# A language-model tower on eight cores: last out_proj with its high parts first, and the second linear's low part, its sum and the third bias on GpSimd

## Chip, cores and metric

One Trainium2 chip, all 8 cores. Every core runs the same program on its own four sequences of 512 tokens, with all the weights. The metric is the device time of the slowest core, in microseconds.

## What is computed

```python
h = table[words] * keep_mask[words]                       # 32 x 512 tokens, 256 channels
# mixer
n = layernorm(h)
u, res = split(n @ in_proj_w.T, [512, 256])
u = causal_conv1d(u, conv_w, taps=4) + conv_b             # per channel
g = u * sigmoid(softplus(u @ dt_proj_w.T + dt_proj_b))
s_t = 0.9 * s_(t-1) + 0.1 * g_t                           # scan over the sequence
h = h + (s @ out_proj_w.T + res)
# ffn: one linear, both operands rounded to an fp6 grid in blocks of 32 with a scale each
n = layernorm(h)
xd, wd = mx_quantize_dequantize(n), mx_quantize_dequantize(ffn_weight)
h = h + (xd @ wd.T + ffn_bias)
```

## The kernel before

Each core takes its sequences one after the other (numbered 0 to 3; LAST is 3) through the same stages, and the stages of neighbouring sequences overlap. Nothing is scheduled by a planner: the order of the instructions on each engine is written out by hand as a list of calls at the end of that engine's block, and semaphores join the engines. Each engine works its list in order, so a wait holds all that is behind it.

A matmul in full precision is done with parts of fp32r: an operand is split into a high part (a rounded copy, made on ScalarE) and a low part (the rest, a subtraction on GpSimd or VectorE), and three products are summed: high x high, high x low weight, low x high weight. So `g` becomes `g_hi` (`last_split_g`, L646, on ScalarE) and `g_lo` (L423, on GpSimd).

The scan runs on the out_proj's result, as both are linear: out_proj on TensorE into PSUM, scan on VectorE into `scanned`, then TensorE transposes it back to rows (`merge`), adds the residual product, and VectorE adds `h` (`add_h`, L965) and takes the moments (L981 to L1004). GpSimd turns them into rstd and nmr (L441), ScalarE normalises (`normalise2`, L651), VectorE finds the block maxima, scales, rounds to the grid and dequantises into `xd` (L1007 to L1039).

The last sequence is worked in two halves of 256 tokens up to the merge, and in three parts (`LAST_PARTS`, L48) behind it. Its out_proj, `last_out_proj(half)` (L1361), goes through the two output tiles d and, in each, the four channel tiles k with all three products of one k in a row; `g_hi` and `g_lo` come in pairs of k.

The linear of the sequences differs by sequence:

- 0 and 1: `xd` is turned by DMA through HBM into `xT`. ScalarE makes the high part (`split_xT`, L668), VectorE the low part (`split_xT`, L1048), TensorE multiplies into PSUM (`linear`, L1450), VectorE adds the result to `h2` (`add_linear`, L1053). The bias is added to `h2` beforehand on GpSimd (`add_bias`, L451). SP stores.
- 2: TensorE transposes `xd` (`transpose_xd`, L1238), ScalarE copies it from PSUM (`copy_xT`, L672), TensorE multiplies in full fp32 (`last_linear`, L1483). The bias comes as products of a row of -1 with the bias in two parts (`bias_rows`, L1469), ahead of the linear in the same PSUM bank. ScalarE copies the result (`copy_linear`, L677), GpSimd adds it (`add_copy`, L457), ScalarE's queue stores.
- LAST: as 2, with bias rows, but VectorE adds each part and SP stores it.

The second sequence's linear (`linear(1)`) and the third's share the PSUM tile `psZ`, so the third's bias rows wait until the second's sum is made (`result_ready`, 2).

The orders of before around the change:

```python
# GpSimd
last_split_g(1, 0); last_split_g(1, 1); last_inverse_root2(0); last_inverse_root2(1); add_copy(0); add_copy(1)
# ScalarE
last_split_g(1, 1); split_xT(1); normalise2(2); normalise2(LAST, 0); copy_xT(2, 0); copy_xT(2, 1)
# VectorE
scan(LAST, 0, 0); scan(LAST, 1, 0); split_xT(1); add_h(LAST, 0)   # ... round_to_grid(2), scans, dequantise(2)
add_linear(1); block_max(LAST, 0); add_h(LAST, 1)
# TensorE
last_out_proj(1); last_residual(1); linear(1); last_merge(1); transpose_xd(2, 0); transpose_xd(2, 1)
bias_rows(2, 0); bias_rows(2, 1); last_linear(2, 0); last_linear(2, 1)
```

Of the kernel before, what the change touches and what calls it, by code (L numbers as in the profile page):

```python
# [52 lines left out]
def lm_tower_kernel(nc, x, table, in_wT, small, dt_wT, out_wT, ffn_w, ffn_b, out):  # L53
# [15 lines left out]
    with ExitStack() as ctx:  # L69
# [6 lines left out]
        def sem(name):  # L76
            return ctx.enter_context(nc.semaphore(name))
# [64 lines left out]
        def to_blocks(n):  # L142
# [54 lines left out]
        amax_ready, bscale_ready, brecip_ready, q_ready, xd_ready, xd_turned = (  # L197
            sem(n) for n in ("amax_ready", "bscale_ready", "brecip_ready", "q_ready", "xd_ready", "xd_turned"))
        xT_hi_ready, xT_lo_ready, xT_copied = (sem(n) for n in ("xT_hi_ready", "xT_lo_ready", "xT_copied"))
        bias_added, linear_psum, half_linear_psum, linear_copied, copy_added, result_ready = (  # L200
            sem(n) for n in ("bias_added", "linear_psum", "half_linear_psum", "linear_copied", "copy_added", "result_ready"))
        stored = sems("stored", 2)
# [11 lines left out]
        def half_span(half):  # L214
            return slice(half * C // 2, (half + 1) * C // 2)
# [76 lines left out]
        @block.sync  # L292
        def _(sp):

            sp.dma_start(ids[:], x).then_inc(ids_loaded, 16)
            for k in range(KD):
                sp.dma_start(in_stage[:, k, :], in_wT[k * P:(k + 1) * P]).then_inc(in_loaded[k], 16)
            for half in range(2):

                sp.wait_ge(first_gathered[2 if half == 0 else C - 1], 16)  # L300
                for k in range(M)[half_span(half)]:
                    sp.dma_start(dt_stage[:, k, :], dt_wT[k * P:(k + 1) * P]).then_inc(dt_loaded[half], 16)
            sp.wait_ge(gathered[1][1], 16 * C // 2)
            sp.dma_start(ow_stage[:], out_wT.rearrange("(k p) o -> p k o", p=P)).then_inc(ow_loaded, 16)
            sp.dma_start(fw, ffn_w.rearrange("(t p) k -> p t k", p=P)).then_inc(ffn_loaded, 16)
            sp.dma_start(bias[:], ffn_b.partition_broadcast(P)).then_inc(bias_loaded, 16)

            def load_blocks(to, turned, loaded):

                for q in range(QUARTERS):  # L310
                    blocks = turned.rearrange("(a j) (q n) -> q j a n", a=QUARTERS, q=QUARTERS)[q]
                    sp.dma_start(to[q * BLOCK:(q + 1) * BLOCK, :].rearrange("j (a n) -> j a n", a=QUARTERS),
                                 blocks).then_inc(loaded, 16)

            def reorder_n():
                sp.wait_ge(n_turned, 1)
                sp.dma_start(turned_n, n_blocks).then_inc(n_written, 16)
                sp.wait_ge(n_written, 16)
                load_blocks(nT, turned_n, nT_loaded)

            def reorder_x(s):
                sp.wait_ge(x_written, 16 * (s + 1))
                if s > 0:
                    sp.wait_ge(xT_lo_ready, s)
                load_blocks(xT, turned_x, xT_loaded)

            def store(s, chunks=slice(0, C)):
                sp.dma_start(out_rows[s][:, chunks], h2_of(s)[:, chunks]).then_inc(stored[s % 2], 16)


            reorder_n()
            reorder_x(0)
            sp.wait_ge(result_ready, 1)
            store(0)

            reorder_x(1)
            sp.wait_ge(result_ready, 2)
            store(1)

            for part in range(len(LAST_PARTS)):  # L340
                sp.wait_ge(result_ready, 3 + part)
                store(LAST, span(part))
            sp.wait_ge(stored[0], 16 * (NSEQ // 2 - 1 + 2))
            sp.wait_ge(stored[1], 16 * (NSEQ // 2 - 1 + len(LAST_PARTS)))

        @block.gpsimd
        def _(pool):
# [103 lines left out]
            def add_bias(s):  # L451
# [2 lines left out]
                pool.tensor_tensor(h2[:, s % 2], h2[:, s % 2], bias[:].unsqueeze(1).to_broadcast([P, C, D]),  # L454
                                   ALU.add).then_inc(bias_added, 1)

            def add_copy(half):  # L457
                h2_half = h2[:, 0, half_span(half)]
                pool.wait_ge(linear_copied, half + 1)
                if half == 0:  # L460

                    pool.wait_ge(xd_ready, nth(LAST, len(LAST_PARTS) - 1))
                pool.tensor_tensor(h2_half, h2_half, linear_copy[:, half_span(half)], ALU.add).then_inc(copy_added, 1)
# [60 lines left out]
            inverse_root2(2)  # L524
            last_split_g(1, 0)
            last_split_g(1, 1)
            last_inverse_root2(0)
            last_inverse_root2(1)

            add_copy(0)  # L530
# [3 lines left out]
        def _(act):  # L534
# [137 lines left out]
            def copy_xT(s, turn):  # L672
                t = slice(turned_chunks(s, turn).start * P, turned_chunks(s, turn).stop * P)
                act.wait_ge(xd_turned, turned_before(s, turn) + 1)
                act.activation(last_xT(s)[:, :, t], xd_psum(s, turn), ACT.Copy).then_inc(xT_copied, 1)

            def copy_linear(half):  # L677

                cs = half_span(half)
                if half == 0:  # L680
                    act.wait_ge(half_linear_psum, 1)
                else:
                    act.wait_ge(linear_psum, 3)
                act.activation(linear_copy[:, cs], linear_result(2)[:, cs], ACT.Copy).then_inc(linear_copied, 1)
# [107 lines left out]
            last_tanh(1, 1)  # L792
            last_split_g(1, 0)
            last_split_g(1, 1)
            split_xT(1)
            normalise2(2)
            normalise2(LAST, 0)
            copy_xT(2, 0)
            copy_xT(2, 1)
            normalise2(LAST, 1)  # L800
# [10 lines left out]
        def _(dve):  # L811
# [343 lines left out]
            last_gate(1, 1)  # L1155
            scan(LAST, 0, 0)
            scan(LAST, 1, 0)
            split_xT(1)
            add_h(LAST, 0)
            statistics2(LAST, 0)  # L1160
            last_variance2(0)
# [1 line left out]
            block_scale(2)  # L1163
            inverse_scale(2)
            round_to_grid(2)
            scan(LAST, 0, 1)
            scan(LAST, 1, 1)
            dequantise(2)
            add_linear(1)

            block_max(LAST, 0)
            add_h(LAST, 1)
            statistics2(LAST, 1)
            last_variance2(1)
            block_scale(3, 0)
            inverse_scale(3, 0)
            round_to_grid(3, 0)
            dequantise(3, 0)
            block_max(3, 1)
# [14 lines left out]
        def _(pe):  # L1194
# [166 lines left out]
            def last_out_proj(half):  # L1361

                t = half_tokens(half)
                if half == 0:
                    psU_convolved(LAST)
                for d in range(KD):
                    o = slice(d * P, (d + 1) * P)
                    for k in range(M):
                        if d == 0 and k % 2 == 0:
                            pe.wait_ge(g_hi_ready[k + 1], nth(LAST, half))  # L1370
                        to = y_psum_tile(LAST, d, half)
                        pe.matmul(to, ow_hi[:, k, o], g_hi[:, k, t], start=(d == 0 and k == 0), stop=False)
                        pe.matmul(to, ow_lo[:, k, o], g_hi[:, k, t], start=False, stop=False)
                        if d == 0 and k % 2 == 0:
                            pe.wait_ge(g_lo_ready[k + 1], nth(LAST, half))
                        ins = pe.matmul(to, ow_hi[:, k, o], g_lo[:, k, t], start=False,
                                        stop=(d == KD - 1 and k == M - 1))
                ins.then_inc(y_psum[1], 1)

            def out_proj_k(s, d, k):  # L1380
# [87 lines left out]

            def bias_rows(s, part):  # L1469

                if s == 2:
                    pe.wait_ge(result_ready, 2)
                elif part == 2:
                    pe.wait_ge(scan_ready[0], nth(LAST, 0))
                    pe.wait_ge(scan_ready[1], nth(LAST, 0))
                else:
                    pe.wait_ge(h2_ready[part], nth(LAST))
                first, last = (half_span(part) if s == 2 else span(part)).start, (half_span(part) if s == 2 else span(part)).stop
                for c in range(first, last):
                    to = linear_result(s)[:, c] if s == 2 else linear_result(s, part)[:, c - first]  # L1480
                    pe.matmul(to, minus_ones[:], bias_split[:], start=(c == first), stop=False)

            def last_linear(s, turn, only=None):  # L1483

# [6 lines left out]
                for c in chunks if only is None else chunks[only:only + 1]:  # L1491
                    for k in range(KD):
                        ins = pe.matmul(to[:, c - first_chunk, :], last_xT(s)[:, k, c * P:(c + 1) * P], ffn_T[:, k, :],  # L1493
                                        start=False, stop=(c == bank_chunks[-1] and k == KD - 1))
                if s == 2 and turn == 0:
                    ins.then_inc(half_linear_psum, 1)
                elif c == bank_chunks[-1]:
# [72 lines left out]
            last_out_proj(1)  # L1570
            last_residual(1)
            linear(1)
            last_merge(1)
            transpose_xd(2, 0)
            transpose_xd(2, 1)
            pe.wait_ge(bias_split_ready, 1)
            bias_rows(2, 0)
            bias_rows(2, 1)
            last_linear(2, 0)
            last_linear(2, 1)  # L1580
            transpose_xd(LAST, 0)
            bias_rows(LAST, 0)
            bias_rows(LAST, 1)
            bias_rows(LAST, 2)
# [50 lines left out]
```

## Time and profile before

| | |
|---|---|
| median of 3 runs | 149.65 us (149.6 to 149.68) |
| the profiled execution | 150.39 us |
| its span on the slowest core (core 4) | 148.6 us |
| spans of the other cores | 146.4 to 148.1 us |
| granted TensorE clock, all cores | 0.997 to 1.000 of full |
| busy share of the span | PE 90%, weight loads 78%, DVE 83%, GpSimd 60%, ACT 56% |
| chain that ended last, by engine | PE 67%, DVE 17%, DMA 4%, GpSimd 4%, issue 3%, ACT 2% |

A span runs from the first to the last instruction of the core. A group of rows names the view it comes from; all times are microseconds from the span's start. In the rows PE is TensorE, DVE is VectorE, ACT is ScalarE, POOL is GpSimd; L1003 is line 1003 of the kernel. Behind a row stands, in brackets, how long the engine had been idle and what ended that.

### The profile page before, as it was taken

The page shows a single profiled execution, that of the slowest core. Times are in us where ns is not written, and L with a number is a line of the kernel's source. Part 1 is how long each engine was busy: PE and PEld are TensorE (multiplying, and loading weights), DVE is VectorE, ACT ScalarE, POOL GpSimd, SP SyncE. Part 2 cuts the span into 40 slices and gives each one's busy share as a digit, 9 for nine tenths or more (in the row PEclk, how much of TensorE's full clock was granted, in tenths as well). Part 3 has the DMA queues.
Part 4 walks back from the last instruction along what each step waited for, and adds up shares of the span by engine and source line. Part 5 has one row for each costly group of instructions (what it writes and reads, how often), then busy time and mean ns, then how long its engine had stood idle before and what let it go on. Part 6 is the DMA issues. An engine that isn't in the chain of part 4 may idle for free.

```text
span 148.6 us, 2196 instructions; the slowest of 8 cores (146.4 to 148.6 us)
## 1 busy us (share of the span) xinstructions
PE 134.0 (90%) x768; PEld 115.7 (78%) x768; DVE 123.3 (83%) x207; ACT 83.4 (56%) x162; POOL 88.7 (60%) x102
## 2 busy tenths in 40 slices
PE   0088988999999999999999999999999989999990
PEld 0086977866888799888879888888999989987770
DVE  0156599999799998999999977899999798999951
ACT  3255479287899854489980368952230769022530
POOL 5753837957979975929992649949044197200260
PEclk9999999999999999999999999999999999999999
DMA  4858226401400013000003543000302500003007
GB/s 39 245 124 216 76 83 172 77 0 40 106 2 2 0 40 106 0 0 0 0 4 141 156 155 113 0 4 2 139 0 123 145 21 0 0 0 132 15 21 262
DMA packets 7195, 10.26 MB, mean 69 GB/s; under 512 B 1040, under 2 KB 5520, under 8 KB 7184
## 3 DMA queue, kind: packets, MB, share of 16 engines
q1 hardware_dynamic: 5440, 6.43, 15.3%
q0 software_dynamic: 768, 2.11, 5.6%
q10 hardware_dynamic: 976, 1.59, 2.8%
q8 instruction: 6, 0.10, 0.3%
q14 instruction: 5, 0.04, 0.1%
HBM read 6.45 MB, written 3.67 MB: 68 GB/s over the span
## 4 chain that ended last, share of the span: by engine, by line
PE 67%; DVE 17%; DMA 4%; POOL 4%; issue 3%; ACT 2%; DVEq 0%; ACTq 0%; POOLq 0%
DVE u L932 6%; PE psT L1390 4%; PE psT L1393 4%; PE psT L1389 4%; PE psU L1294 3%; PE psU L1301 3%; PE psU L1295 3%; DMA rows<-table,ids 3%; PE psZ L1324 3%; PE psZ L1318 3%; PE psT L1324 3%; PE psT L1318 3%; PE psT L1319 3%; PE psZ L1319 3%; PE psZ L1493 2%
## 5 line engine op out<-in xcount | busy, mean ns | idle before, releaser
L414 POOL TENSOR_TENSOR u_lo<-u,u_hi 128x512 fp32r<-128x512 f32 x16 | 21.6, 1362 | 16.1 <-ACT u_hi L625 15.6
L932 DVE SCALAR_TENSOR_TENSOR u<-psU,smalls,u 128x511 f32<-128x511 f32 (+2 forms) x36 | 25.8, 744 | 1.4 <-ACT u L618 0.8
L365 POOL DMA_INDIRECT rows<-table,ids x16 | 17.3, 1078 | 5.6 <-issue 4.0
L420 POOL TENSOR_TENSOR g_lo<-g,g_hi 128x512 fp32r<-128x512 f32 x12 | 16.8, 1414 | 3.5 <-ACT g_hi L636 3.3
L625 ACT ACTIVATE u_hi<-u 128x512 fp32r<-128x512 f32 x16 | 10.0, 630 | 11.7 <-DVE u L932 11.7
L618 ACT ACTIVATE u<-psU,smalls 128x512 f32<-128x512 f32 x12 | 9.2, 774 | 5.3 <-PE psU L1301 4.6
L1199 PE MATMUL psZ<-ident 128*128 128x128 f32 x20 | 4.8, 428 | 7.9 <-DMA rows<-table,ids 7.9
L1318 PE MATMUL psZ<-u_hi,dt_hi 128*128 128x512 f32 x24 | 9.7, 404 | 1.2 <-ACT u_hi L625 1.2
L1199 PEld LDWEIGHTS psZ<-ident 128*128 128x128 f32 x20 | 4.5, 332 | 7.8 <-issue 7.8
L1318 PE MATMUL psT<-u_hi,dt_hi 128*128 128x512 f32 x24 | 9.6, 400 | 0.0
L1389 PE MATMUL psT<-g_hi,ow_hi 128*128 128x512 f32 x24 | 9.6, 399 | 0.0
L1409 PE MATMUL psO<-in_hi,nT_hi 128*128 128x256 f32 x32 | 9.5, 298 | 0.0
L1390 PE MATMUL psT<-g_hi,ow_lo 128*128 128x512 f32 x24 | 9.5, 396 | 0.0
L1393 PE MATMUL psT<-g_lo,ow_hi 128*128 128x512 f32 x24 | 9.5, 396 | 0.0
L1319 PE MATMUL psZ<-u_hi,dt_lo 128*128 128x512 f32 x24 | 9.5, 396 | 0.0
L1319 PE MATMUL psT<-u_hi,dt_lo 128*128 128x512 f32 x24 | 9.5, 396 | 0.0
L577 ACT ACTIVATE n<-rows,nmr,rstd 128x256 f32<-128x256 f32 x14 | 7.4, 591 | 3.3 <-POOL nmr L407 3.1
L561 ACT ACTIVATE rows<-rows 128x256 f32<-128x256 f32 x16 | 7.8, 502 | 2.6 <-DMA rows<-table,ids 2.6
L932 DVE SCALAR_TENSOR_TENSOR u<-psO,smalls,u 128x511 f32<-128x511 f32 (+2 forms) x12 | 8.7, 743 | 0.5 <-ACT u L618 0.2
L1410 PE MATMUL psO<-in_lo,nT_hi 128*128 128x256 f32 x32 | 9.0, 283 | 0.0
L1411 PE MATMUL psO<-in_hi,nT_lo 128*128 128x256 f32 x32 | 9.0, 281 | 0.0
L1324 PE MATMUL psT<-u_lo,dt_hi 128*128 128x512 f32 x24 | 8.5, 397 | 0.0
(207 smaller groups left out, 440.8 us busy)
## 6 DMA issues: line engine op xcount, KB each, us to landing
dt_stage<-dt_wT SPq DMA_DIRECT2D x4, 256.0 KB, 3.4
turned_x<-linear_copy ACTq DMA_DIRECT2D x2, 512.0 KB, 3.0
xT<-turned_x SPq DMA_DIRECT2D x8, 128.0 KB, 3.0
out<-h SPq DMA_DIRECT2D x2, 512.0 KB, 3.7
g<-in_wT SPq DMA_DIRECT2D x2, 384.0 KB, 5.3
ow_stage<-out_wT SPq DMA_DIRECT2D x1, 512.0 KB, 4.7
turned_n<-xT SPq DMA_DIRECT2D x1, 512.0 KB, 2.9
xT<-turned_n SPq DMA_DIRECT2D x4, 128.0 KB, 3.0
```

The source lines that it names most:

```text
L365: pool.indirect_dma_start(out=rows[:, s, c, :], out_offset=None, in_=table, in_offset=at).then_inc(done, 16)
L414: pool.tensor_tensor(u_lo[:, m, :], u[:, m, :], f32(u_hi[:, m, :]), ALU.subtract).then_inc(u_lo_ready[m], 1)
L420: pool.tensor_tensor(g_lo[:, m, :], g[:, m, :], f32(g_hi[:, m, :]), ALU.subtract).then_inc(g_lo_ready[m], 1)
L625: act.activation(u_hi[:, m, :], u[:, m, :], ACT.Copy).then_inc(u_hi_ready[m], 1)
L932: dve.scalar_tensor_tensor(u[:, m, back:T], u_psum_tile(s, m)[:, 0:T - back], conv_w[:, m, TAPS - 1 - back:TAPS - back], u[:, m, back:T], ...
L1318: pe.matmul(z_psum_tile(m), dt_hi[:, k, o], u_hi[:, k, :], start=(k == 0), stop=False)
L1319: pe.matmul(z_psum_tile(m), dt_lo[:, k, o], u_hi[:, k, :], start=False, stop=False)
L1324: ins = pe.matmul(z_psum_tile(m), dt_hi[:, k, m * P:(m + 1) * P], u_lo[:, k, :], start=False, stop=(k == M - 1))
L1389: pe.matmul(psT[:, d, :], ow_hi[:, k, o], g_hi[:, k, :], start=(k == 0), stop=False)
L1390: pe.matmul(psT[:, d, :], ow_lo[:, k, o], g_hi[:, k, :], start=False, stop=False)
L1393: ins = pe.matmul(psT[:, d, :], ow_hi[:, k, o], g_lo[:, k, :], start=False, stop=(k == M - 1))
L1409: pe.matmul(psO[:, c, :], nT_hi[:, s % 2, k, t], in_hi[:, k, RES], start=(start and k == 0), stop=False)
```

## The change

- `last_out_proj`: the products of both output tiles with `g_hi` come first, pair of k by pair of k, and then all products with `g_lo`.
- Second linear: the low part of `xT` moves from VectorE to GpSimd (`second_xT_lo`). Its result is copied from PSUM by ScalarE (`copy_second`) and added on GpSimd (`add_second`) instead of being added on VectorE. SP's store of the second sequence and ScalarE's `copy_linear` wait for that sum.
- Third linear: its bias is added on GpSimd (`add_bias(2)`), the bias rows go, and its first product opens the PSUM bank. It waits for the copy of the second's result.
- Order: on TensorE the third sequence's transposes go ahead of `last_merge(1)`; on VectorE `dequantise(2)` goes ahead of the last two scans, and the first part's scale ahead of `add_h(LAST, 1)`; on ScalarE `normalise2(2)` goes ahead of `split_xT(1)`.

```diff
# SyncE
-            sp.wait_ge(result_ready, 2)
+            sp.wait_ge(second_added, 1)
             store(1)
...
# GpSimd
+            def second_xT_lo():
+                pool.wait_ge(xT_hi_ready, 2)
+                pool.tensor_tensor(by_token(xT_lo[:]), xT_by_token, f32(by_token(xT_hi[:])),
+                                   ALU.subtract).then_inc(xT_lo_ready, 1)
+
+            def add_second():
+                pool.wait_ge(second_copied, 1)
+                pool.tensor_tensor(h2[:, 1], h2[:, 1], linear_copy[:], ALU.add).then_inc(second_added, 1)
...
             last_split_g(1, 1)
+            second_xT_lo()
             last_inverse_root2(0)
+            add_bias(2)
+            add_second()
             last_inverse_root2(1)
...
# ScalarE
+            def copy_second():
+                act.wait_ge(linear_psum, 2)
+                act.activation(linear_copy[:], psZ_chunks, ACT.Copy).then_inc(second_copied, 1)
+
             def copy_linear(half):
                 cs = half_span(half)
+                act.wait_ge(second_added, 1)
...
             last_split_g(1, 1)
+            normalise2(2)
             split_xT(1)
-            normalise2(2)
             normalise2(LAST, 0)
+            copy_second()
             copy_xT(2, 0)
...
# VectorE
             scan(LAST, 1, 0)
-            split_xT(1)
             add_h(LAST, 0)
...
             round_to_grid(2)
+            dequantise(2)
             scan(LAST, 0, 1)
             scan(LAST, 1, 1)
-            dequantise(2)
-            add_linear(1)
 
             block_max(LAST, 0)
+            block_scale(3, 0)
+            inverse_scale(3, 0)
             add_h(LAST, 1)
             statistics2(LAST, 1)
             last_variance2(1)
-            block_scale(3, 0)
-            inverse_scale(3, 0)
             round_to_grid(3, 0)
...
# TensorE, last_out_proj
+                to = [y_psum_tile(LAST, d, half) for d in range(KD)]
+                for pair in range(2):
+                    pe.wait_ge(g_hi_ready[2 * pair + 1], nth(LAST, half))
+                    for d in range(KD):
+                        o = slice(d * P, (d + 1) * P)
+                        for k in range(M)[pair_of(pair)]:
+                            pe.matmul(to[d], ow_hi[:, k, o], g_hi[:, k, t], start=(d == 0 and k == 0), stop=False)
+                            pe.matmul(to[d], ow_lo[:, k, o], g_hi[:, k, t], start=False, stop=False)
+                for pair in range(2):
+                    pe.wait_ge(g_lo_ready[2 * pair + 1], nth(LAST, half))
+                    for d in range(KD):
+                        for k in range(M)[pair_of(pair)]:
+                            ins = pe.matmul(to[d], ow_hi[:, k, d * P:(d + 1) * P], g_lo[:, k, t], start=False,
+                                            stop=(d == KD - 1 and k == M - 1))
...
# TensorE, order
             linear(1)
-            last_merge(1)
             transpose_xd(2, 0)
             transpose_xd(2, 1)
-            pe.wait_ge(bias_split_ready, 1)
-            bias_rows(2, 0)
-            bias_rows(2, 1)
+            last_merge(1)
+            pe.wait_ge(second_copied, 1)
             last_linear(2, 0)
             last_linear(2, 1)
             transpose_xd(LAST, 0)
+            pe.wait_ge(bias_split_ready, 1)
             bias_rows(LAST, 0)
```

## Rows read from the trace of the kernel before

**Rows 1.** Chain that ended last, in order of time: start, us, what.
```profile
124.46 1.97 DVE xT_lo L1050
```

**Rows 2.** Instructions in order of time, VectorE, 71 to 105 us: start, us, what.
```profile
71.88 0.52 DVE L1015 TENSOR_SCALAR bscale<-amax 128x32 f32<-128x32 f32 x1
...
88.92 1.22 DVE L918 TENSOR_TENSOR nT_lo<-xT,nT_hi 128x1024 fp32r<-128x1024 f32 x1
...
104.19 0.18 DVE L1015 TENSOR_SCALAR bscale<-amax 128x32 f32<-128x32 f32 x1
```

**Rows 3.** Instructions in order of time, GpSimd, 69 to 91 us.
```profile
69.95 2.41 POOL L454 TENSOR_TENSOR h<-h,bias 128x1024 f32<-128x1024 f32 x1 [0.36 <-ACT n L661]
...
88.97 1.22 POOL L439 TENSOR_TENSOR nmr<-nm,rstd 128x4 f32<-128x4 f32 x1
```

**Rows 4.** Instructions in order of time, TensorE, 119 to 140 us.
```profile
119.43 0.28 PE L1372 MATMUL psU<-g_hi,ow_hi 128*128 128x256 f32 x1
...
122.99 0.28 PE L1409 MATMUL psO<-in_hi,nT_hi 128*128 128x256 f32 x1
...
124.43 1.05 PE L1445 MATMUL psO<-ident,scanned 128*128 128x128 f32 x8
...
129.62 0.28 PE L1463 MATMUL psZ<-ffn_hi,xT_hi 128*128 128x256 f32 x1
...
132.50 1.05 PE L1445 MATMUL psO<-ident,scanned 128*128 128x128 f32 x8
133.89 1.09 PE L1248 MATMUL psT<-ident,xd 128*128 128x128 f32 x8 [0.34 <-DVE xd L1038]
...
135.75 3.72 PE L1493 MATMUL psZ<-ffn_T,xT 128*128 128x256 f32 x16
139.44 0.66 PE L1248 MATMUL psT<-ident,xd 128*128 128x128 f32 x4
```

**Rows 5.** Instructions in order of time, VectorE, 123 to 140 us.
```profile
123.19 1.26 DVE L961 TENSOR_TENSOR_SCAN scanned<-decay,psU 128x256 f32<-128x256 f32 x2 [0.79 <-PE psU L1376]
...
126.35 0.67 DVE L970 TENSOR_TENSOR dt_stage<-rows,psO 128x512 f32<-128x512 f32 x1
...
128.20 0.17 DVE L1003 TENSOR_SCALAR nm<-mv 128x2 f32<-128x2 f32 x1
...
130.20 1.23 DVE L1028 SCALAR_TENSOR_TENSOR q<-n,brecip 128x1024 fp8e4<-128x1024 f32 x1
131.34 1.38 DVE L961 TENSOR_TENSOR_SCAN scanned<-decay,scanned,psU 128x256 f32<-128x256 f32 x2
132.63 1.20 DVE L1038 SCALAR_TENSOR_TENSOR xd<-q,bscale 128x1024 f32<-128x1024 fp8e4 x1
133.75 1.21 DVE L1058 TENSOR_TENSOR h<-h,psZ 128x1024 f32<-128x1024 f32 x1
...
138.69 0.69 DVE L1038 SCALAR_TENSOR_TENSOR xd<-q,bscale 128x512 f32<-128x512 fp8e4 x1
139.31 0.42 DVE L1009 TENSOR_REDUCE amax<-n 128x8 f32<-128x256 f32 x1
```

**Rows 6.** Instructions in order of time, ScalarE, 122 to 140 us.
```profile
122.97 1.04 ACT L670 ACTIVATE xT_hi<-xT 128x1024 fp32r<-128x1024 f32 x1
123.92 2.06 ACT L661 ACTIVATE n<-h,nmr,rstd 128x256 f32<-128x256 f32 x4
131.52 1.10 ACT L661 ACTIVATE n<-dt_stage,nmr,rstd 128x256 f32<-128x256 f32 x2 [5.53 <-DVE q L1028]
...
138.68 1.09 ACT L661 ACTIVATE n<-dt_stage,nmr,rstd 128x256 f32<-128x256 f32 x2 [3.01 <-POOL nmr L448]
```

**Rows 7.** Instructions in order of time, GpSimd, 122 to 130 us.
```profile
122.66 0.20 POOL L439 TENSOR_TENSOR nmr<-nm,rstd 128x4 f32<-128x4 f32 x1
122.81 2.54 POOL L426 TENSOR_TENSOR g_lo<-g,g_hi 128x512 fp32r<-128x512 f32 x2
128.52 0.70 POOL L446 TENSOR_TENSOR rstd<-ve,neg_half 128x2 f32<-128x2 f32 x1 [3.17 <-DVE ve L1004]
```

More of the change, by code:

```diff
@@ L199, in lm_tower_kernel @@
         xT_hi_ready, xT_lo_ready, xT_copied = (sem(n) for n in ("xT_hi_ready", "xT_lo_ready", "xT_copied"))
+        second_copied, second_added = sem("second_copied"), sem("second_added")
         bias_added, linear_psum, half_linear_psum, linear_copied, copy_added, result_ready = (
@@ L336, in _ @@
             reorder_x(1)
-            sp.wait_ge(result_ready, 2)
+            sp.wait_ge(second_added, 1)
             store(1)
             for part in range(len(LAST_PARTS)):
-                sp.wait_ge(result_ready, 3 + part)
+                sp.wait_ge(result_ready, 2 + part)
                 store(LAST, span(part))
@@ L1365, in last_out_proj @@
                     psU_convolved(LAST)
[L1366 to L1377, printed above, removed]
+                to = [y_psum_tile(LAST, d, half) for d in range(KD)]
[12 more added lines that the diff above has]
+                                            stop=(d == KD - 1 and k == M - 1))
                 ins.then_inc(y_psum[1], 1)
@@ L1469, in bias_rows @@
             def bias_rows(s, part):
-                if s == 2:
-                    pe.wait_ge(result_ready, 2)
-                elif part == 2:
+                if part == 2:
                     pe.wait_ge(scan_ready[0], nth(LAST, 0))
@@ L1477, in bias_rows @@
                     pe.wait_ge(h2_ready[part], nth(LAST))
[L1478 to L1481, printed above, removed]
+                for c in range(span(part).stop - span(part).start):
+                    pe.matmul(linear_result(s, part)[:, c], minus_ones[:], bias_split[:], start=(c == 0), stop=False)
             def last_linear(s, turn, only=None):
@@ L1493, in last_linear @@
                         ins = pe.matmul(to[:, c - first_chunk, :], last_xT(s)[:, k, c * P:(c + 1) * P], ffn_T[:, k, :],
-                                        start=False, stop=(c == bank_chunks[-1] and k == KD - 1))
+                                        start=(s == 2 and c == bank_chunks[0] and k == 0), stop=(c == bank_chunks[-1] and k == KD - 1))
                 if s == 2 and turn == 0:
```

## The prediction

> **What bounds the kernel now.** I read the chain that ended last first, in order of time, for the stretch behind 119 us, because the change touches nothing ahead of it; then the instructions of TensorE, VectorE, ScalarE and GpSimd in order of time for the same stretch. In the chain the reader is to see two kinds of links: TensorE's own products (the third sequence's linear, 3.72 us [rows 4]) and, ahead of them, a stretch of about 10 us that is nearly all VectorE. It opens with the second linear's low part, 1.97 us [rows 1]. VectorE has next to no idle time there, TensorE waits for it at the third sequence's transposes (0.34 us idle [rows 4]), and the page's slices show GpSimd nearly empty. So work taken from VectorE is worth its full length, as long as VectorE isn't held up by where that work goes. That last condition decides this case.
>
> The profiled execution took 150.39 us: a span of 148.6 and 1.79 around it. The median of the runs shown is 149.65, which is 0.74 lower. I work in shifts against the trace and add the last shift to the median. All times below are places in the trace of before.
>
> **Two engines and one way to the data.** Before the parts are costed, two pairs of rows. A VectorE scale of 128x32 (L1015) takes 0.18 us, but 0.52 where it starts at 71.88 [rows 2]: GpSimd's bias addition runs from 69.95 for 2.41, that is to 72.36, and the scale ends at 72.40 [rows 2, 3]. The other way round, GpSimd's nmr (normally 0.20 us) took 1.22 from 88.97 and so ended with VectorE's subtraction of two SBUF tiles, 88.92 to 90.14 [rows 2, 3]. A GpSimd operation on two SBUF tiles and such a VectorE operation exclude each other for their whole length; the one that started first finishes. The reduction, the statistics, the scan and the additions with a PSUM operand show no such wait. The Trainium skill says the same (SBUF — State Buffer, "Who interferes with whom": the pair that VectorE shares with GpSimd is an exclusive lock, taken by copies and tensor_scalar in a two-port mode and by operations with two SBUF inputs). By this rule, which the rows above bear out, an offload to GpSimd is no free work for VectorE; without the rule the sum would be the gain of the second rival below.
>
> **Part 1, last out_proj with all high parts first.** Before, half 0 runs from 119.43 to 122.99 [rows 4]; linear(1) has as many products of the same size and takes 2.88, from 129.62 to 132.50 [rows 4], so 0.7 is the wait for the low part. With 16 high products first (1.9) the low parts are there in time: the 0.7 goes. The scans start at 122.5 instead of 123.19 [rows 5], residual and merge end 0.7 earlier.
>
> **Part 2, the second low part leaves VectorE.** VectorE saves 1.97 [rows 1]. add_h then waits for the merge instead (124.43 + 1.05 - 0.7 [rows 4]) and starts at 124.80, not 126.35 [rows 5]; its last moment instructions, nm and ve (128x2), come up at 124.80 + 1.85 = 126.66. GpSimd: ScalarE now normalises the third sequence first, from 122.97 (nmr is ready at 122.86 [rows 7]), 2.06 long, then makes the high part, 1.04 [rows 6]: 125.97. GpSimd subtracts from 126.05. The trace has no 128x1024 subtraction on GpSimd; the nearest row is the bias addition of the same size, 2.41 [rows 3], and the other end is two low parts of 128x512 back to back, 2.54 [rows 7]. I take 2.45: to 128.50. So nm, due at 126.66, meets an operation that began 0.6 earlier and is held until 128.50. The trace shows scales of 128x32 held, none of 128x2; I take the nearer row, held, and keep the free case as a rival. nm stood at 128.20 before [rows 5]: **+0.30**, and parts 1 and 2 have brought nothing. TensorE's linear(1), which starts at about 128.9 (129.62 - 0.7 [rows 4]), has its operand in time; if the subtraction took 0.4 more, it would begin to wait.
>
> **Part 3, third bias on GpSimd.** Behind ve GpSimd makes rstd (0.32 behind nm's start, 0.70 long) and nmr as before; its next operation starts 0.15 behind nmr [rows 5, 7]. So the bias addition starts at about 129.61, for 2.41: to 132.02. VectorE's block_max (about 1.2) runs unhindered, but block_scale (128x32, the very kind that was held) comes up at 129.77, 0.16 too late, and waits until 132.02. Round follows 0.45 behind it, at 132.48 (before 130.20 [rows 5]): **+2.28**. Had block_scale come first, round itself would be held to 132.02: still +1.8. dequantise now follows round directly, at 133.81, where it followed the two scans at 132.63 [rows 5]: +1.18, with xd at 135.01.
>
> **Part 4, rows turned ahead of the last merge; bias rows gone.** TensorE is through linear(1) at 131.8 (2.88 long [rows 4]) and idles for 3.3 us. Transposes at 135.07 (133.89 before), 1.0 long; then the merge, which waits for the second scan: scans 134.93 to 136.31 (1.38 [rows 5]), merge through at 136.9. It takes the place of the bias rows. last_linear(2) starts at 136.9 instead of 135.75 and ends at 140.6 [rows 4]: **+1.15**. The new wait for second_copied holds the rest of TensorE's queue, but ends before: ScalarE's queue has normalise2 of the last sequence ahead of the copy, which waits for round; 0.09 behind round it runs 1.10 [rows 6], the copy (1.04, as another 128x1024) ends at 135.85.
>
> **Part 5, second sum on GpSimd.** VectorE saves 1.21 [rows 5]. GpSimd adds from 135.93, 2.41 long: to 138.34. VectorE, behind scans and block_max, brings block_scale(3,0) at 136.83: held to 138.34, 1.5 us, and add_h queues behind it, though it could have run. add_h at 138.68, nm at 140.53, round(3,0) at 140.62, its dequantise 141.41 to 142.10, before 138.69 to 139.38 [rows 5]: **+2.72**, and 1.5 behind the time when TensorE is free for it. On GpSimd nmr meets that dequantise and waits for its end; normalise2 starts at 142.3 (138.68 [rows 6]), and the last parts' block_max at 142.95 (139.31 [rows 5]): +3.6, of which TensorE's own products in the tail cover some tenths. The end moves by 2.7 to 3.6.
>
> SP's store of the second sequence moves behind the sum, to 138.4; the stores of the last parts come 6 us later, so the queue is free. ScalarE's copy_linear waits for second_added at 138.4, which has passed.
>
> **Sum.** +0.30 (nm) + 1.98 (round) - 1.10 (dequantise) = +1.18; + 1.54 (second hold) = +2.72; + 0.3 of the 0.9 by which the last block_max falls further behind = +3.0. On the profiled execution 153.4, on the median **152.65**; with either end of the bounds above, 52.2 to 53.4 over 100.
>
> **Rivals.**
> - One hold only. If the second sum meets no held instruction (VectorE ahead or behind by more than I think), +1.15 on TensorE remains with some tenths of the tail: 150.8 to 151.7. The rows speak against it, since the sum and block_scale(3,0) overlap by 1.5 us.
> - Free passage, faster. If 128x2 instructions are not held, or GpSimd's subtraction starts after 126.75, nm and ve pass at 126.66, block_scale is held only to 128.50, round runs from 129.0 and dequantise from 130.3, both ahead of the bias addition, which must now wait for them. TensorE finds its rows turned-ready at 131.8 and starts last_linear(2) at 133.75, 2.0 early; the sum on GpSimd (to 136.4) then holds the last nm, normalise2 comes 0.4 early, and with the cover of the tail the end moves by 0.75: 148.9. It decides from 0.1 us at nm. For it: no row of 128x2 being held, and the margin of 0.6 us is made of four engines' times. Against it: every scale that met a long GpSimd operation was held. The Trainium skill (Vector Engine (DVE) Microarchitecture Reference, "Performance modes") says that one-source operations with two elements run in the two-port mode; no row of before shows it, and by it this rival is the unlikely one.
> - A slower TensorE clock. The idle 3.3 us has no counterpart behind the first stage in before, where the granted clock stays at full (2.4 GHz). If it fell to the lower level for the 5.5 us of products behind, they would take up to twice as long; half of that is 155.5. No row of before shows the clock falling, so it is small.
> - The change gives nothing: holds and savings cancel, 149.4 to 149.9.
>
> **How the numbers follow.** Forecast 0.54, one hold 0.16, free passage 0.18, clock 0.08, cancelled 0.04. The likeliest gives 152.6; its own range is 152.1 to 153.4. The range of 8 in 10 goes from free passage at its better end (148.7) to the forecast's end with some tenths more (154.0); the clock is left out. About 0.2% is what a measurement of this kernel can tell from no change. Faster 0.18, same 0.04, slower 0.78.
>
> **What would show it.** Right: nm (L1003's first) or ve with over 1 us where it took 0.17, ending with GpSimd's subtraction; block_scale of the third sequence with about 2.3 us; block_scale of the last one's first part with about 1.5; TensorE idle ahead of the third transposes for about 3 us. Part 1 is right if the out_proj of half 0 takes 2.9 and the scan starts 0.7 early. Wrong: nm at 0.17 while GpSimd subtracts, or round ahead of the bias addition; a GpSimd subtraction of much over 2.6 us would make linear(1) the next wait and the time longer still.

## The result, and the profile of the changed kernel

The changed kernel takes 153.36 us (153.06 to 153.41), the kernel before 149.65 (149.6 to 149.68): a ratio of 1.0243, interval 1.022 to 1.0266, slower. The forecast was 152.65, its range 148.7 to 154.0. The profiled execution took 153.41 with a span of 151.6 on core 4; before, also on core 4, these were 150.39 and 148.6. So the traces lie 3.0 apart, as forecast, and the medians 3.7. One further run of each kernel (163.75 and 160.94 us; in the first, two cores showed a granted clock of 0.84) is in a slower state and left out, as are such runs of the experiments.

VectorE of the changed kernel in order of time, core 4 (start us, us, engine, line, operation, out<-in; L1022 is nm, L1034 a block scale, L1047 round, L1057 dequantise, L1077 the last addition):

```profile
122.50 1.26 DVE L980 TENSOR_TENSOR_SCAN scanned<-decay,psU 128x256 f32<-128x256 f32 x2
...
126.68 1.80 DVE L1022 TENSOR_SCALAR nm<-mv 128x2 f32<-128x2 f32 x1
128.40 0.15 DVE L1023 TENSOR_SCALAR ve<-mv 128x2 f32<-128x2 f32 x1
...
129.71 2.27 DVE L1034 TENSOR_SCALAR bscale<-amax 128x32 f32<-128x32 f32 x1
...
132.41 1.22 DVE L1047 SCALAR_TENSOR_TENSOR q<-n,brecip 128x1024 fp8e4<-128x1024 f32 x1
133.74 1.23 DVE L1057 SCALAR_TENSOR_TENSOR xd<-q,bscale 128x1024 f32<-128x1024 fp8e4 x1
...
136.87 1.32 DVE L1034 TENSOR_SCALAR bscale<-amax 128x16 f32<-128x16 f32 x1
...
141.06 0.69 DVE L1057 SCALAR_TENSOR_TENSOR xd<-q,bscale 128x512 f32<-128x512 fp8e4 x1
...
147.86 0.42 DVE L1077 TENSOR_TENSOR dt_stage<-dt_stage,psU 128x256 f32<-128x256 f32 x1 [0.44 <-PE psU L1508]
```

GpSimd of the same core:

```profile
126.08 2.38 POOL L460 TENSOR_TENSOR xT_lo<-xT,xT_hi 128x1024 fp32r<-128x1024 f32 x1 [0.74 <-ACT xT_hi L683]
...
129.56 2.39 POOL L455 TENSOR_TENSOR h<-h,bias 128x1024 f32<-128x1024 f32 x1
135.81 2.35 POOL L465 TENSOR_TENSOR h<-h,linear_copy 128x1024 f32<-128x1024 f32 x1 [3.86 <-ACT linear_copy L692]
140.44 1.08 POOL L447 TENSOR_TENSOR rstd<-ve,neg_half 128x2 f32<-128x2 f32 x1 [2.29 <-DVE ve L1023]
```

Lay the two lists over each other: nm, of two elements, takes 1.80 where it took 0.17 [rows 5] and ends with the subtraction (128.46); the third sequence's scale takes 2.27 and ends with the bias addition (131.95); the last sequence's scale takes 1.32 and ends with the sum (138.16). Behind them, round starts at 132.41 (130.20 [rows 5]), dequantise at 133.74 (132.63), the last sequence's dequantise at 141.06 (138.69). The scans start 0.69 earlier than in [rows 5], and that 0.69 is gone at nm.

TensorE of the same core:

```profile
135.02 1.09 PE L1265 MATMUL psT<-ident,xd 128*128 128x128 f32 x8 [3.06 <-DVE xd L1057]
135.95 1.83 PE L1464 MATMUL psO<-ident,scanned 128*128 128x128 f32 x8
137.57 4.55 PE L1508 MATMUL psZ<-ffn_T,xT 128*128 128x256 f32 x16
141.96 0.60 PE L1265 MATMUL psT<-ident,xd 128*128 128x128 f32 x4
```

The 3.06 us of idle were forecast. What stands behind them was not: the merge takes 1.83 (1.05 in [rows 4]) and the third linear 4.55 (3.72). Stretches of core 4 and core 1 (us, busy time of PE, PEld, DVE, ACT and POOL, then PEclk, DMA share, GB/s):

```profile
136.00:141.00 5.00, 5.00 (x21) 4.46 (x21) 4.78 (x12) 0.80 (x2) 2.71 (x2) 0.66 0.30 105
```

```profile
141.00:146.00 5.00, 4.65 (x17) 3.75 (x17) 2.93 (x10) 2.11 (x5) 2.49 (x2) 0.66 0.00 0
```

TensorE was granted 0.66 of full speed here, a mix of its two levels; in the kernel before it kept 0.997 to 1.000. On core 4 the slow stretch lies under a wait: the third linear ends at about 142, and the last rows come from VectorE at 141.75. On core 1 it lies later, in the last sequence's own products, where nothing covers it. TensorE of core 1:

```profile
141.42 2.07 PE L1508 MATMUL psO<-ffn_T,xT 128*128 128x256 f32 x4 [0.35 <-ACT xT L688]
...
143.72 1.55 PE L1508 MATMUL psO<-ffn_T,xT 128*128 128x256 f32 x4
```

On core 4 these two groups take 1.13 and 1.03.

One measure makes the kernels comparable, since cores reach this stage up to 2.4 us apart: the **tail**, from the start of VectorE's first scan of the last sequence to the start of its last addition (on core 4 here 147.86 - 122.50 = 25.36). Before, it is 21.60 to 21.81 on all eight cores. The scans start earlier with the new out_proj: counted from its first product, by 0.69 to 0.75 on cores 0 to 4 and by 0.87 to 1.18 on cores 5 to 7. So the shift of a core is its tail's growth less that. The values fall into two clusters in several kernels. Mostly the second holds the cores on which products of the last sequence ran slow. In e1 four cores of the first cluster (24.84 to 25.06) have some of these too, and only core 6 (24.26) has none. On core 2 of the changed kernel it is the stretch before (transposes, merge and third linear 1.97, 1.91 and 4.73) that ran slow throughout; e4's two cores are told of below.

| kernel | tail of most cores, us | of the others |
|---|---|---|
| before | 21.60 to 21.81 | |
| changed | 25.36 to 25.66 | 26.07, 26.83 (cores 2, 1) |
| e1 | 24.26 to 25.06 | 26.02 to 26.46 (3 cores) |
| e2 | 25.28 to 25.65 | 26.87 (1) |
| e3 | 23.99 to 24.54 | 25.29 to 25.53 (3) |
| e4 | 21.31 to 21.60 | 22.56, 22.83 (cores 5, 1) |
| e5 | 21.90 to 22.17 | |
| e7 | 24.71 to 25.12 | 26.25 (1) |
| e8 | 25.30 to 25.58 | 26.86 to 26.98 (3) |
| e9, e9_again | 20.97 to 21.07 | |
| e10 | 23.48 to 23.58 | 25.07 to 25.24 (3) |
| e11 | 25.46 to 25.80 | |

### The profile page after: what moved, and what is told of

Read it like the earlier page. It is cut to its first block, busy times and chain, and to the rows that moved or that the text cites. A ratio compares the mean times of both kernels' runs of the same rounds, so it can differ in the third digit from the quotient of the medians.

```text
span 151.6 us, 2193 instructions; the slowest of 8 cores (149.7 to 151.6 us)
## 1 busy us (share of the span) xinstructions
PE 134.7 (89%) x764; PEld 116.7 (77%) x764; DVE 125.2 (83%) x205; ACT 84.1 (56%) x163; POOL 95.3 (63%) x105
## 4 chain that ended last, share of the span: by engine, by line
PE 65%; DVE 20%; DMA 4%; POOL 3%; issue 3%; ACT 2%; DVEq 0%; ACTq 0%
DVE u L951 6%; PE psT L1409 4%; PE psT L1412 4%; PE psT L1408 4%; PE psU L1311 3%; PE psU L1318 3%; PE psU L1312 3%; PE psZ L1341 3%; DMA rows<-table,ids 3%; PE psT L1341 2%; PE psZ L1335 2%; PE psT L1336 2%; PE psZ L1336 2%; PE psT L1335 2%; DVE bscale L1034 2%
## 5 line engine op out<-in xcount | busy, mean ns | idle before, releaser
L674 ACT ACTIVATE n<-dt_stage,nmr,rstd 128x256 f32<-128x256 f32 x4 | 2.2, 594 | 12.8 <-DVE q L1047 7.7
```

## The experiments

Theory throughout: VectorE's small instructions with a scalar (nm and the scales) are held by whichever long GpSimd operation is under way, and these holds are the loss. Each kernel is compared with runs of the kernel before on the same chip (149.85 us for e1 to e4, 150.35 for e5 to e9, 149.85 for the rest).

**e1_bias_late: the third bias out of the way of the third scale.**

```diff
-            add_bias(2)
             last_inverse_root2(1)
+            add_bias(2)
+            pool.wait_ge(bias_added, 3)
```

> The changed kernel with the third bias moved on GpSimd behind the last rstd and nmr, where GpSimd idles; all else stays. Theory, GpSimd's long operations hold VectorE: the third's block_scale takes 0.2 us instead of 2.27, round comes about 2.1 us earlier, nm stays held (1.8), and the second sum starts earlier with it and holds the last part's block_scale still by about 1.3; the tail gives some of it back: 150.2 to 151.2 us, about 2.7 less than the changed kernel. Rival, the time went into TensorE's order or its clock: the bias costs nothing where it is, and the time stays at 153.1 to 153.6.

Measured 152.42 (151.92 to 152.97), ratio 1.018 [1.0113, 1.0247]: 0.9 under the changed kernel, with intervals that overlap, and above the expected 150.2 to 151.2. VectorE, core 0:

```profile
128.51 0.18 DVE L1035 TENSOR_SCALAR bscale<-amax 128x32 f32<-128x32 f32 x1
...
139.65 1.23 DVE L1035 TENSOR_SCALAR bscale<-amax 128x8 f32<-128x8 f32 x1
```

The third scale is free (0.18 instead of 2.27): this hold came from the bias addition. But the bias addition, now at 138.49 for 2.36, makes a scale of the last parts take 1.23 instead of 0.17, and on seven of the eight cores the clock fell in the tail, which on three of them costs some 2 us against core 6. The next stretch of core 0 stands at the lower of TensorE's two levels, 0.50:

```profile
140.00:143.00 3.00, 2.71 (x7) 1.82 (x8) 2.90 (x9) 1.11 (x3) 0.85 (x1) 0.50 0.00 0
```

**e2_sum_vector: the second sum back on VectorE.**

```diff
-            add_second()                 # GpSimd; ScalarE's copy_second() goes too
...
+            add_linear(1)                # VectorE, behind the last scans
```

> The changed kernel with the second linear's sum back on VectorE, between the last scans and block_max; low part and third bias stay on GpSimd. Theory, holds: VectorE pays 1.13 us for the sum and is spared the hold of 1.32 at the last sequence's first block_scale, so nothing is gained or lost: 153.0 to 153.6 us. Rival, the sum's hold is a loss by itself that goes with it: 1.3 less than the changed kernel, about 152.0.

Measured 153.12 (152.92 to 153.56), ratio 1.0221 [1.016, 1.0282]: as the theory had it. The last sequence's scale is free (0.17 for 1.32), but the sum costs VectorE 1.19. The rival's 152.0 lies under the interval. The offload of this sum had gained nothing: one hold bought one addition.

**e3_low_vector: the second low part back on VectorE.**

```diff
-            second_xT_lo()               # GpSimd
...
-            normalise2(2)                # ScalarE
             split_xT(1)
+            normalise2(2)
...
+            split_xT(1)                  # VectorE, behind scan(LAST, 1, 0)
```

> The changed kernel with the second low part back on VectorE, and ScalarE's high part back ahead of the third's normalise; bias and sum stay on GpSimd. Theory, holds: VectorE pays about 1.05 us for the low part while it would wait for the merge anyway, nm is no longer held (0.17 instead of 1.80) and comes at about 127.0 instead of 128.4; the third bias still holds block_scale by about 2.3, and all behind is 1.3 early: 151.8 to 152.4 us. Rival, the low part was worth its length on VectorE and GpSimd's holds are not the cause: the time rises by 1 us or more, to 154.4.

Measured 152.18 (151.91 to 152.26), ratio 1.0157 [1.0079, 1.0235], inside the expectation. nm takes 0.17 again. The third scale still waits 2.26 for the bias addition, which comes earlier with it: the holds are of one kind, and each comes wherever the two engines overlap.

**e4_outproj_only: the kernel before with the new `last_out_proj` alone** (the diff of that function in the change).

> The kernel before with the new order of last_out_proj alone. Theory A, a waiting VectorE operation goes ahead of GpSimd's next one: the scans end 0.7 us earlier, the low part on VectorE now asks while GpSimd's first g_lo of the second half runs and goes in between the two (124.1 to 125.2), add_h comes about 1.2 us earlier and the end with it: 148.4 to 148.9 us. Theory B, GpSimd's back-to-back operations keep VectorE out until both are done (125.35 as before): nothing is gained, 149.5 to 149.8.

Measured 149.49 (148.13 to 149.9), ratio 0.9958 [0.9922, 0.9993]: by the ratio 0.6 less, with an interval from 0.1 to 1.2, which can't tell a part of the 0.7 from the whole. The median lies at the edge of theory B's range, but the traces show theory A on six of the eight cores: VectorE's subtraction goes in between the two `g_lo`, and their tails are 0.1 to 0.4 shorter. GpSimd, then VectorE, core 2 (the pair takes 2.53 there in the kernel before):

```profile
121.42 3.53 POOL L426 TENSOR_TENSOR g_lo<-g,g_hi 128x512 fp32r<-128x512 f32 x2
```

```profile
122.43 1.37 DVE L1050 TENSOR_TENSOR xT_lo<-xT,xT_hi 128x1024 fp32r<-128x1024 f32 x1 [0.27 <-ACT xT_hi L670]
```

Cores 1 and 5 miss that gap, and their tails are 1.0 longer. The slowest core of this execution is core 1; ScalarE and VectorE:

```profile
122.37 1.06 ACT L670 ACTIVATE xT_hi<-xT 128x1024 fp32r<-128x1024 f32 x1 [1.51 <-DMA xT<-turned_x]
```

```profile
123.46 2.00 DVE L1050 TENSOR_TENSOR xT_lo<-xT,xT_hi 128x1024 fp32r<-128x1024 f32 x1 [1.01 <-ACT xT_hi L670]
```

The turned rows of the second sequence arrive by DMA 1.51 us after ScalarE is ready for them, so the high part is late, VectorE idles 1.01 for it and then meets GpSimd's second `g_lo`. Neither expectation had this wait. On core 5 the high part is late as well (0.37 idle), without a wait for the DMA in its rows.

**e5_quarters: all three GpSimd operations stay there, each cut in four of 128x256**, as here:

```diff
-                pool.tensor_tensor(h2[:, 1], h2[:, 1], linear_copy[:], ALU.add).then_inc(second_added, 1)
+                for c in range(C):
+                    ins = pool.tensor_tensor(h2[:, 1, c], h2[:, 1, c], linear_copy[:, c], ALU.add)
+                ins.then_inc(second_added, 1)
```

> The changed kernel with GpSimd's three long operations (low part, third bias, second sum) each cut into four of 128x256; places and orders stay. Theory, exclusion lasts for one instruction and a waiting VectorE operation goes ahead of GpSimd's next: no hold is longer than about 0.7 us, nm and ve may each meet one, round comes at about 129.4 in the profiled core's times instead of 132.4, and 2 us go: 150.3 to 151.8 us. Rival, GpSimd keeps the way to the data over back-to-back instructions: holds of 1.8, 2.3 and 1.3 us as before the cut, 153 to 154.

Measured 149.27 (148.62 to 149.96), ratio 0.9942 [0.9908, 0.9976]: faster than the kernel before, and better than the theory's range. VectorE, then GpSimd, core 3:

```profile
125.50 0.17 DVE L1032 TENSOR_SCALAR nm<-mv 128x2 f32<-128x2 f32 x1
...
126.89 0.18 DVE L1044 TENSOR_SCALAR bscale<-amax 128x32 f32<-128x32 f32 x1
...
132.09 0.21 DVE L1044 TENSOR_SCALAR bscale<-amax 128x16 f32<-128x16 f32 x1
```

```profile
124.90 2.83 POOL L467 TENSOR_TENSOR xT_lo<-xT,xT_hi 128x256 fp32r<-128x256 f32 x4 [0.73 <-ACT xT_hi L693]
...
130.16 2.79 POOL L457 TENSOR_TENSOR h<-h,bias 128x256 f32<-128x256 f32 x4
132.92 2.77 POOL L474 TENSOR_TENSOR h<-h,linear_copy 128x256 f32<-128x256 f32 x4
```

nm and the third scale pass where one quarter of the subtraction (0.73) ends and the next begins. Cutting costs GpSimd some 0.4 an operation. Nothing else was moved, so the loss is the length of a single GpSimd instruction, not the work on GpSimd. With VectorE on time TensorE idles 0.74 at most in this stretch, and in this execution the clock is 1.000 on every core; in five of the other nine, one or two cores show 0.982 to 0.988.

**e7_write_only: the bias addition replaced by a write without a read** (a memset of a dead 128x2048 tile).

```diff
-            add_bias(2)
+            pool.memset(f32(u_lo[:]), 0.0)
```

> The changed kernel with GpSimd's third bias (reads two tiles, 2.4 us) replaced by filling a dead tile of 128x2048 with zero at the same place (reads nothing, about 2 us); the third bias is left out of the result. Theory A, any long GpSimd operation holds VectorE's scales: block_scale takes about 1.9 us. Theory B, only GpSimd's reads do: 0.18.

One run, 152.42, and the kernel leaves out the third bias. VectorE, then GpSimd, core 5:

```profile
128.54 1.68 DVE L1034 TENSOR_SCALAR bscale<-amax 128x32 f32<-128x32 f32 x1
```

```profile
128.37 1.81 POOL L539 MEMSET u_lo<- 128x2048 f32 x1
```

The scale again ends with GpSimd's instruction (130.22 and 130.18), though this one reads nothing. So the hold doesn't need the two sources of a GpSimd addition.

**e8_clock_kept: the changed kernel with idle products in the 3 us gap.**

```diff
             linear(1)
+            pe.wait_ge(gated[3], nth(LAST, 1))
+            keep_clock(psT[:, 0, 0:P], 13)
             transpose_xd(2, 0)
```

> The changed kernel with 13 products of no use on TensorE in the 3 us between linear(1) and the third sequence's transposes, into a PSUM tile that the transposes open anew. Theory, the lower clock lies mostly beside VectorE's held chain: the granted clock stays at 1.00 behind 132 us, last_linear(2) takes 3.7 instead of up to 4.7, and the time falls by 0.1 to 0.6, to 152.6 to 153.2 us. Rival, the clock carries the loss: below 152.

Measured 153.82 (153.5 to 154.18), ratio 1.0243 [1.0145, 1.034]: no gain, and above either expectation. On core 1 the third linear takes 3.62, at full clock, and TensorE then waits for the last rows; TensorE, core 1:

```profile
140.36 0.66 PE L1265 MATMUL psT<-ident,xd 128*128 128x128 f32 x4 [1.34 <-DVE xd L1057]
...
143.60 1.92 PE L1508 MATMUL psO<-ffn_T,xT 128*128 128x256 f32 x4
```

Behind that next idle the slow products appear in the tail of three cores (26.86 to 26.98). The fall was moved there, not taken away. The idle alone doesn't decide it: it is 1.33 to 1.35 on all eight cores, and on the other five the products behind it take 1.13 and 1.03.

**e9_no_holds: no small VectorE instruction left where a long GpSimd operation runs.** nm and ve of the last sequence on GpSimd, the third bias as TensorE's rows again, the last sequence's first scale back behind `add_h(LAST, 1)`. The low part and the sum stay on GpSimd.

```diff
+                pool.tensor_tensor(nm2[:, cs], mv2[:, cs, 0], minus_1[:, cs], ALU.mult).then_inc(mean2_ready, 1)
+                pool.tensor_tensor(ve2[:, cs], mv2[:, cs, 1], eps[:, cs], ALU.add).then_inc(var2_ready, 1)
...
-            add_bias(2)
...
-            block_scale(3, 0)
-            inverse_scale(3, 0)
             add_h(LAST, 1)
             statistics2(LAST, 1)
             last_variance2(1)
+            block_scale(3, 0)
+            inverse_scale(3, 0)
...
             last_merge(1)
-            pe.wait_ge(second_copied, 1)      # now in bias_rows
+            pe.wait_ge(bias_split_ready, 1)
+            bias_rows(2, 0)
+            bias_rows(2, 1)
```

> The changed kernel with every long hold taken out by order: the last sequence's nm and ve on GpSimd itself (behind its subtraction) instead of VectorE, the third bias as TensorE's bias rows again, the last part's first scale behind add_h again; out_proj order, low part and second sum on GpSimd, transposes ahead of the merge stay. Theory: block_scale of the third is held only to GpSimd's end of the subtraction (some 0.6 us), round at about 129.0 in the profiled core's times (130.2 before the change, 132.4 after), TensorE has its rows turned when linear(1) is done, and the end comes about 1 us before that of the kernel before: 148.2 to 149.2 us. Rival, the offload costs more than its holds (ScalarE's copy, GpSimd's late nmr): 149.7 or more.

> The same kernel as e9 once more, against the kernel before in another set of runs. If its lead is real: 148.4 to 149.0, ratio 0.985 to 0.995. If it came from a high run of the kernel before: ratio 0.996 to 1.0.

Measured 148.82 (148.65 to 149.04), ratio 0.9899 [0.983, 0.9968], inside the expectation, and in a second set of runs 148.31, ratio 0.9897 [0.9845, 0.9948], 0.1 under the expected times and inside the expected ratio. It beats both kernels. VectorE, core 4:

```profile
127.61 0.64 DVE L1034 TENSOR_SCALAR bscale<-amax 128x32 f32<-128x32 f32 x1
...
135.26 0.14 DVE L1034 TENSOR_SCALAR bscale<-amax 128x16 f32<-128x16 f32 x1
```

Only 0.46 of a hold is left, where the scale meets the end of the subtraction. The tail is 21.0 on every core, 0.6 to 0.8 under the kernel before, and starts 0.7 earlier: together the 1.5 that is measured. So the change gains once the holds are gone, but less than what VectorE is spared (1.97 [rows 1] and 1.21 [rows 5]): on core 4 the chain that ended last is now TensorE alone from 123 us to the last addition.

**e10_moments_pool: the changed kernel with nm and ve alone on GpSimd** (the first two lines of e9's diff).

> The last two moment instructions of the last sequence (nm and ve, 128x2) go from VectorE to GpSimd, where they stand behind the 128x1024 subtraction; the rest is the changed kernel, third bias and second sum on GpSimd included. Theory (a held instruction holds the order of everything behind it: nm's 1.80 us is what brings block_scale behind the start of the bias addition): block_max starts at about 126.7, block_scale comes up at 127.9, is held only to the subtraction's end at 128.5, and round (129.0) and dequantise (130.3) pass ahead of the bias addition, which waits for them. The dequantised rows are ready at about 131.5, when TensorE is through its second linear, so there is no 3 us of idle TensorE and no fall of its clock. The second sum still holds the last sequence's first scale, about 1.9 earlier than in the changed kernel: 149.3 to 150.8. Rival (the scale is held by the bias addition whoever makes nm): 152.8 to 153.6, scale about 2.2 us.

Measured 151.94 (151.29 to 152.35), ratio 1.0142 [1.0105, 1.0179], between the two. VectorE, then GpSimd, core 1:

```profile
126.80 0.73 DVE L1035 TENSOR_SCALAR bscale<-amax 128x32 f32<-128x32 f32 x1
...
127.96 1.23 DVE L1048 SCALAR_TENSOR_TENSOR q<-n,brecip 128x1024 fp8e4<-128x1024 f32 x1
129.29 3.38 DVE L1058 SCALAR_TENSOR_TENSOR xd<-q,bscale 128x1024 f32<-128x1024 fp8e4 x1
```

```profile
129.20 2.38 POOL L459 TENSOR_TENSOR h<-h,bias 128x1024 f32<-128x1024 f32 x1
```

The theory's first half holds: with nm out of the way, scale and round pass ahead of the bias addition. Its second half falls: the addition starts in the 0.1 us between round (to 129.19) and dequantise (129.29), and dequantise is held 2.15. One hold of 2 us on VectorE's path was changed for another. The clock then fell in the tail of three cores (1.5 to 1.7 us each), and the slowest core sets the time.

**e11_both_gaps: e8 with 10 more idle products ahead of the last sequence's first transposes.**

> The changed kernel with 13 idle products ahead of the third transposes, as in e8, and 10 more ahead of the last sequence's first transposes, the gap in which e8's clock fell. Theory (the holds alone cost 2.9 us on a core whose tail keeps its clock, the slow products of the tail the rest on the cores that they hit): granted clock at 1.00 from 129 to the end on every core, no product of 128x256 x4 in the tail over 1.2 us, all cores within 1 us of each other, 152.3 to 152.9. Rival (the clock costs nothing, the excess over the trace's 2.9 is in the comparison of profile and median): 153.2 to 153.8 with the clock at 1.00.

Measured 152.95 (152.5 to 154.06), ratio 1.0216 [1.0173, 1.0259]: 3.1 over the kernel before, just above the theory's range. Every core's tail is 25.46 to 25.80 and no slow cluster is left; the spans still differ by 1.8, not 1, since the cores reach the stage at different times. TensorE, core 5:

```profile
140.10 2.39 PE L1216 MATMUL psT<-ident 128*128 128x128 f32 x20
142.33 0.60 PE L1265 MATMUL psT<-ident,xd 128*128 128x128 f32 x4
...
143.62 1.13 PE L1508 MATMUL psO<-ffn_T,xT 128*128 128x256 f32 x4
```

The idle products run 0.8 past the time when the last sequence's rows are ready (dequantise ends at 141.53), and the first of the last sequence's three additions comes 5.03 behind the start of that dequantise instead of 4.85 on core 4 of the changed kernel: 0.2 is their own price. With the clock kept, the holds cost about 2.9. This kernel and the changed one differ by less than their intervals, so the clock's share of the time is shown by the tails core by core, not by the medians.

## Why the prediction was right, and where it was wrong

- **Parts 2, 3 and 5, the holds: right in kind and nearly in size.** Part 2 put nm at 126.66 and its hold to 128.50: 126.68 and 128.48. Part 3 gave round +2.28 and dequantise +1.18: +2.21 and +1.11. Part 5 gave the last scale a hold of 1.5: 1.32, since the sum began at 135.81, 0.1 early, and took 2.35 instead of 2.41. So the last sequence's dequantise moved by 2.37, not 2.72, its block maxima by 3.16, not 3.6, and the last addition by 2.88, against 3.0 taken: the shifts up to there had been put 0.35 too large and the share of the tail 0.2 too small (0.5 instead of 0.3), which partly cancel. The bounds beside the sum were added wrongly: 2.7 and 3.6 on the median give 152.35 and 153.25, not 152.2 and 153.4, and the measured 153.36 lies above them. e1, e2 and e3 freed one hold each; e5 took away their length alone and turned the loss into a gain. The Trainium skill says that an operation of two elements with one source in SBUF runs in the two-port mode (Vector Engine (DVE) Microarchitecture Reference, "Performance modes"). The trace agrees: nm, of that size, was held 1.6 us beyond its own 0.17.
- **Part 1: right at the scans, 0.69 for 0.7.** That nm's hold takes it all was right too. What it brings alone was not asked; e4 gives 0.6 by its ratio, with an interval from 0.1 to 1.2.
- **Part 4, last_linear(2) +1.15: too small.** It started 1.82 late, because the merge ran at the lower clock, and ended 2.7 late. That cost next to nothing here, since the last rows were as late: on core 4 TensorE took them up 0.2 after they were ready.
- **The clock rival's step "No row of before shows the clock falling, so it is small" failed.** In every core's profile the granted clock fell (means of 0.971 to 0.989). That the kernel before has no such row is no evidence, as it has no such idle stretch there either. The rival's price failed the other way: half of a doubling, 155.5, for what costs little under VectorE's lateness and 1.2 to 1.7 us on a core whose tail it hits (up to 2.2 in e1).
- **The step from one core to the median: too small, 3.0 for 3.7.** The sum was worked on core 4, which moved by 2.9. By tails, less what the new out_proj brings, six cores moved by 2.7 to 3.2 and cores 2 and 1 by 3.6 and 4.3. Over the eight cores the spans of the two profiled executions grew by 3.4 on average: 4.0 by the tails, less 0.8 at the scans, and 0.2 because the stage begins later. The other 0.3 lies in the three runs of the kernel before: their median is 149.65, that of its 34 runs beside the experiments 149.92. An estimate of the clock's share of the 3.4 is 0.3: the mean tail is 25.74, and 25.4 in e11 without the price of its idle products.
- **"Work taken from VectorE is worth its full length" does not hold without holds either.** e9 takes the low part and the sum, 3.2 us, from VectorE and gains 1.5, of which 0.7 is the earlier scan. TensorE is the next limit, and part of the 1.97 was itself a hold: on core 4 the same subtraction took 1.23 in e4.
- **Part 5's nmr:** not nmr but rstd was held on GpSimd, by round (1.08 instead of 0.70 [rows 7]). The end is nearly the same.
- **The rival "free passage": it rightly hung on nm, which was held, and its course was wrong.** It said that the bias addition would wait for dequantise. In e10, the closest to it, dequantise waited for the addition. The Trainium skill's "Issue order, not op shape, decides who blocks" (SBUF — State Buffer, "Who interferes with whom") is borne out by these rows: 0.09 us of lead cost dequantise 2.15.

## What to carry to other kernels

An operation given to GpSimd isn't free for VectorE: lay its start and end over VectorE's list and look for instructions like nm and the scales (TENSOR_SCALAR rows, one SBUF source), however small, and for ones with two SBUF sources, that come due inside; each waits to the end, and a wait moves what follows into the next GpSimd operation. The reductions and statistics in these stretches did not wait. Cutting the GpSimd operation into short pieces, or moving the few tiny instructions that fall into it, turned the loss into a gain here. Taking work off one engine is worth only what the next one leaves over. A new idle stretch of TensorE had a second price here, its clock, and it was paid on cores where slow products had no cover.

## What the runs showed of the hardware that was not expected

- A GpSimd memset, which reads nothing, held VectorE's scale 1.5 us beyond its own 0.18 (e7).
- A waiting VectorE instruction goes in between two GpSimd operations that stand back to back: on six cores of e4 the pair of `g_lo` took 3.52 to 3.62 us instead of about 2.53, with VectorE's subtraction in between. The other way round, GpSimd took a gap of 0.1 us between two VectorE instructions (e10).
- TensorE's clock fell at different places on different cores of one execution. Behind an idle of about 1.34 us there were slow products on three cores of eight in e8 and on seven in e1. What decides it stays open.
